# Mamba scan plus window attention on one core: B split into bfloat16 parts by way of memory, four early units in float32, 54 products with B on GpSimd

**Profiler page.** The page is one execution under the profiler, slowest core; times in us unless marked ns, Lnnn a source line. Parts: engine busy times, 40 slices in busy tenths (PEclk is TensorE's granted clock), DMA queues, the critical chain, the costliest instruction groups (busy, mean ns, idle before and its releaser), DMA issues. The chain is left out here.

```text
span 1094.4 us, 9566 instructions
## 1 busy us (share of the span) xinstructions
PE 1010.2 (92%) x3234; PEld 365.6 (33%) x3234; DVE 895.0 (82%) x588; ACT 531.4 (49%) x557; POOL 889.4 (81%) x362
## 2 busy tenths in 40 slices
PE   7899999999999998999996979899999999999568
PEld 2233333333333332333332323323333333333122
DVE  1299999989999998999999999800587798989982
ACT  5766757876775774667666646120303013011212
POOL 0089999989998999899989999500498989999990
PEclk9989999989999998999999999979999999999679
DMA  3345667646676665765556875276786897956102
GB/s 92 120 161 177 224 190 181 188 162 207 213 195 179 193 233 171 192 195 182 190 201 182 202 229 209 70 184 96 159 131 119 148 161 134 170 91 83 37 0 82
DMA packets 115872, 173.25 MB, mean 158 GB/s; under 512 B 64506, under 2 KB 77536, under 8 KB 115824
## 3 DMA queue, kind: packets, MB, share of 16 engines
q1 hardware_dynamic: 112368, 165.66, 58.4%
q10 hardware_dynamic: 3456, 6.99, 2.2%
HBM read 147.91 MB, written 11.23 MB: 145 GB/s over the span
## 5 line engine op out<-in xcount | busy, mean ns | idle before, releaser
L723 POOL TENSOR_TENSOR hc<-h,c_rep 128x1024 f32<-128x1024 f32 x191 | 446.7, 2358 | 34.3 <-DVE h L776 31.0
L776 DVE TENSOR_TENSOR_SCAN h<-a,bu 128x1024 f32<-128x1024 f32 x192 | 434.6, 2281 | 14.7 <-issue 0.9
L455 PE MATMUL y_ps<-hc,ident 128*128 128x512 f32 x768 | 372.7, 610 | 10.1 <-POOL hc L723 9.3
L611 ACT ACTIVATE a<-dt,a_neg 128x1024 f32<-128x1024 f32 x192 | 217.8, 1145 | 120.1 <-DVE h L776 119.6
L455 PEld LDWEIGHTS y_ps<-hc,ident 128*128 128x128 f32 x768 | 141.8, 191 | 207.9 <-issue 175.3
L1265 POOL TENSOR_TENSOR prod_p<-vw,at 128x3584 f32<-128x3584 f32 x18 | 130.4, 7244 | 82.4 <-ACT at L1220 81.1
L763 DVE TENSOR_TENSOR bu<-bu,u 128x1024 f32<-128x1024 f32 x145 | 175.6, 1211 | 17.4 <-PE bu L425 17.3
L733 POOL TENSOR_TENSOR b_rep<-b_rep,u 128x1024 f32<-128x1024 f32 x47 | 110.8, 2357 | 48.4 <-DMA b_rep<-bc_d 48.4
L1120 PE MATMUL sc_ps<-x,w_up 128*64 128x480 f32 (+3 forms) x672 | 142.2, 574 | 0.0
L1120 PE MATMUL sc_ps<-x,w_low 96*64 96x480 f32 (+6 forms) x672 | 136.5, 556 | 0.0
L1208 ACT ACTIVATE sc<-sc_ps,rel 128x512 f32<-128x512 f32 x24 | 16.5, 688 | 223.6 <-PE sc_ps L1120 223.6
(11 more groups left out here) (130 smaller groups left out, 823.2 us busy)
## 6 DMA issues: line engine op xcount, KB each, us to landing
c_rep<-bc_d SPq DMA_DIRECT2D x128, 512.0 KB, 4.0
c_rep<-bc_d SPq DMA_DIRECT2D x128, 256.0 KB, 4.1
b_rep<-bc_d SPq DMA_DIRECT2D x32, 512.0 KB, 5.3
vw<-v_d SPq DMA_DIRECT2D x24, 532.0 KB, 8.5
x<-qk SPq DMA_DIRECT2D x66, 140.0 KB, 4.5
b_rep<-bc_d SPq DMA_DIRECT2D x30, 256.0 KB, 5.1
scores_d<-sc ACTq DMA_DIRECT2D x48, 98.0 KB
at<-scores_d SPq DMA_DIRECT2D x48, 98.0 KB, 4.7
```

The lines of the kernel that those rows point to most:

```text
L455: mm = pe.matmul(y_ps[:, cols(th)], ident[:, :], hc[:, k % HC_RING, cols(th)], start=(n == 0 and d == 0), stop=(n == N_ST - 1))
L611: nc.scalar.activation(a[:, k % A_RING, :], dt[:, tile % 2, :], ACT.Exp, scale=a_neg[:, kind_of(tile), n:n + 1]).then_inc(exp_done, 1)
L723: nc.gpsimd.tensor_tensor(hc[:, k % HC_RING, :], h[:, k % H_RING, :], c_rep[:, k % C_RING, :], ALU.mult).then_inc(hc_done, 1)
L776: nc.vector.tensor_tensor_scan(scan_order(h[:, k % H_RING, :], d), scan_order(a[:, k % A_RING, :], d), scan_order(bu[:, k % 2, :], d), 0.0 ...
```

**Starting point.**

| | before |
|---|---|
| median of 3 runs | 1096.44 us |
| the profiled execution: its time, its span | 1097.0 us, 1094.4 us |
| busy over the span: TensorE, VectorE, GpSimd, ScalarE | 1010.2, 895.0, 889.4, 531.4 us |
| scan on VectorE | 192 x 2281 ns |
| product with C on GpSimd | 191 x 2358 ns |
| first scan starts | 52.04 us |

**Computes.**

```python
dbl = xr @ W_xproj                      # 6 columns for dt, 16 for B, 16 for C
dt = softplus(dbl[..., :6] @ W_dt + b_dt)
Bm, Cm = dbl[..., 6:22], dbl[..., 22:38]
A = -exp(A_log)                         # 192 channels x 16 states
def step(h, inp):                       # over 1024 positions
    dt_t, B_t, C_t, x_t = inp
    h = exp(dt_t[:, :, None] * A) * h + (dt_t * x_t)[:, :, None] * B_t[:, None, :]
    return h, einsum('ben,bn->be', h, C_t)
```

**Modification.** The operand W_xproj holds B and C once instead of three times, so dbc has 38 rows and not 102. After a sequence's B and C are stored to memory, ScalarE fetches B back as 128 partitions of 128 columns (16 states by 8 blocks), the three parts are made there by ScalarE and GpSimd, stored to a scratch in memory and loaded into st as 48 rows. These five steps stand 2, 4, 5, 6 and 8 units behind the end of the xp job. Units 0 to 3 don't use the parts: they spread B of float32 straight from dbc, and TensorE does them ahead of and between the conv jobs of tile 1. The first sequence is split on ScalarE and GpSimd too. The list of units whose product with B is GpSimd's grows from 47 to 54. Two conv jobs and one xp job in the table stand one unit earlier.

```diff
@@ -20,7 +20,8 @@
 PAIR_ROWS = E_HI
 LN_EPS = 1e-5
 A_RING, H_RING, HC_RING, C_RING, SUM_LAG = 4, 4, 4, 4, 3
-ROWS = 3 * 2 * N_ST + RANK
+ROWS = 2 * N_ST + RANK
+B_ROWS, B_COLS = 3 * N_ST, L // 8
 LOADS = [4, 7, 12, 8]
 
 
...
@@ -75,7 +77,7 @@
     (57, "var", 3, 0), (58, "var", 3, 1), (60, "conv", 6, 0), (63, "conv", 6, 1), (68, "dt", 5, 0), (68, "dt", 5, 1),
     (70, "conv", 7, 0), (73, "conv", 7, 1), (78, "z", 1, 0), (79, "z", 1, 1),
     (81, "xp", 2, 0, 0), (83, "xp", 2, 0, 1), (86, "dt", 6, 0), (86, "dt", 6, 1),
-    (88, "z", 2, 0), (89, "z", 2, 1), (91, "conv", 8, 0), (94, "conv", 8, 1), (99, "xp", 3, 0, 0), (101, "xp", 3, 0, 1),
+    (88, "z", 2, 0), (89, "z", 2, 1), (90, "conv", 8, 0), (93, "conv", 8, 1), (98, "xp", 3, 0, 0), (100, "xp", 3, 0, 1),
     (104, "dt", 7, 0), (104, "dt", 7, 1), (106, "out", 0, 0), (107, "out", 0, 1), (109, "out", 1, 0),
     (110, "out", 1, 1), (112, "conv", 9, 0), (115, "conv", 9, 1), (120, "dt", 8, 0), (120, "dt", 8, 1),
     (122, "conv", 10, 0), (125, "conv", 10, 1), (130, "xp", 2, 1, 0),
...
@@ -89,10 +91,11 @@
 DONE_AT = {p[1:]: p[0] + STEPS.get(p[1], 1) for p in PLAN}
 CONVS = [j[1] for j in JOBS if j[0] == "conv" and j[2] == 0]
 SEQS = [j[1:3] for j in JOBS if j[0] == "xp" and j[3] == 0]
-POOL_UNITS = (4, 7, 14, 17, 20, 23, 28, 33, 38, 45, 50, 57, 63, 66, 68, 73, 76, 79, 82, 84, 93, 97, 99, 102, 108, 111,
-              115, 118, 121, 126, 129, 132, 137, 144, 148, 157, 160, 162, 165, 170, 173, 176, 179, 182, 185, 187, 189)
+POOL_UNITS = (4, 6, 8, 14, 17, 20, 23, 26, 31, 35, 38, 44, 48, 51, 58, 62, 65, 67, 73, 76, 79, 82, 84, 88, 93, 96, 98,
+              101, 104, 109, 111, 114, 117, 121, 126, 129, 132, 135, 141, 144, 147, 150, 156, 160, 162, 165, 170, 173,
+              176, 178, 181, 184, 187, 189)
 B_RING, B_AHEAD, B_LOAD = 2, 4, 4
-MID_LAG, LOWEST_LAG = 5, 6
+SPLIT_LAGS = (2, 4, 5, 6, 8)
 
 
 def groups_of(b):
...
@@ -414,16 +421,24 @@
                 if k >= UNITS or k in POOL_UNITS:
                     return
                 tile, n = divmod(k, N_ST)
-                if k == first_product(tile):
+                if k == 0:
+                    left(pe, J("xp", 0, 0, 1))
+                if k == (first_product(tile) if tile else min(set(range(EARLY_UNITS, N_ST)) - set(POOL_UNITS))):
                     for s in tile_seqs(tile):
-                        pe.wait_ge(st_done, SEQS.index(s) + 1)
+                        pe.wait_ge(st_done, 16 * (SEQS.index(s) + 1))
                 if k >= 2:
                     pe.wait_ge(scanned, k - 1)
+                if k < EARLY_UNITS:
+                    for th in range(2):
+                        mm = pe.matmul(bu[:, k % 2, cols(th)], pick_f[0:N_ST, n:n + 1].to_broadcast([N_ST, 128]),
+                                       dbc[0:N_ST, 0, cols(th)], start=True, stop=True)
+                    mm.then_inc(spread, 1)
+                    return
                 for th in range(2):
                     for b, d in tile_seqs(tile):
                         rows = tile_rows(tile, b)
                         mm = pe.matmul(bu[rows, k % 2, cols(th)],
-                                       pick[:, n:n + 1].to_broadcast([ROWS - RANK, rows.stop - rows.start]),
+                                       pick[:, n:n + 1].to_broadcast([B_ROWS, rows.stop - rows.start]),
                                        st[:, seq_slot(b, d), cols(th)], start=True, stop=True)
                 mm.then_inc(spread, 1)
 
...
@@ -476,14 +491,17 @@
                     xp_job(0, 0, th, part)
             for th in range(2):
                 dt_job(0, th)
+            for k in range(2):
+                spread_b(k)
             for th in range(2):
                 for j in range(TAPS):
                     conv_job(1, th, j)
+                spread_b(2 + th)
             pe.wait_ge(set_up, 4)
-            spread_b(0)
             pe.wait_ge(loaded[3], 16 * LOADS[3])
             for k in range(UNITS):
-                spread_b(k + 1)
+                if k + 1 >= EARLY_UNITS:
+                    spread_b(k + 1)
                 front(k)
                 if k >= SUM_LAG:
                     sum_states(k - SUM_LAG)
...
@@ -542,23 +560,44 @@
                 slot = seq_slot(b, d)
                 if b >= 2 and th == 0:
                     act.wait_ge(c_stored[slot], 16)
-                    act.wait_ge(st_done, SEQS.index((b - 2, d)) + 1)
                     act.wait_ge(job_done, J("dt", tile_of("H", 0, d), 1))
                 leave(("xp", b, d, th), dbc[:, slot, cols(th)], bank("xp", b, d, th)[0:ROWS, :], ACT.Copy)
                 if th == 1:
                     left(act, J("xp", b, d, 1))
                     act.dma_start(bc_d[2 * b + d], dbc[0:2 * N_ST, slot, :]).then_inc(c_stored[slot], 16)
-                    if b >= 2:
-                        act.wait_ge(spread, products_before(N_ST * (tile_of("H", 0, d) + 1)))
-                    nc.scalar.activation(st[:, slot, :], dbc[0:ROWS - RANK, slot, :], ACT.Copy).then_inc(st_high, 1)
+
+            def fetch_b(b, d):
+
+                slot, i = seq_slot(b, d), SEQS.index((b, d))
+                act.wait_ge(c_stored[slot], 16 * (b // 2 + 1))
+                if i:
+                    act.wait_ge(b_low, i)
+                rows = bc_d[2 * b + d, 0:N_ST, :].rearrange("n (k c) -> (n k) c", c=B_COLS)
+                act.dma_start(b_left[:, :], rows).then_inc(b_back, 16)
+
+            def high(b, d):
+                i = SEQS.index((b, d))
+                act.wait_ge(b_back, 16 * (i + 1))
+                if i:
+                    act.wait_ge(parts_stored, 16 * i)
+                nc.scalar.activation(b_parts[:, 0, :], b_left[:, :], ACT.Copy).then_inc(b_high, 1)
 
             def middle(b, d):
+                act.wait_ge(b_rest, SEQS.index((b, d)) + 1)
+                nc.scalar.activation(b_parts[:, 1, :], b_left[:, :], ACT.Copy).then_inc(b_mid, 1)
+
+            def store_parts(b, d):
+                i = SEQS.index((b, d))
+                act.wait_ge(b_low, i + 1)
+                act.dma_start(st_d[i].rearrange("q n (k c) -> (n k) q c", c=B_COLS), b_parts[:, :, :])\
+                    .then_inc(parts_stored, 16)
+
+            def load_parts(b, d):
                 slot, i = seq_slot(b, d), SEQS.index((b, d))
-                act.wait_ge(st_rest, i + 1)
-                if i:
-                    act.wait_ge(st_done, i)
-                nc.scalar.activation(st[64:96, slot, :], dbc[64:96, slot, :], ACT.Copy).then_inc(st_mid, 1)
-                nc.scalar.activation(mid[0:32, :], dbc[0:32, slot, :], ACT.Copy).then_inc(st_mid, 1)
+                act.wait_ge(parts_stored, 16 * (i + 1))
+                if b >= 2:
+                    act.wait_ge(spread, products_before(N_ST * (tile_of("H", 0, d) + 1)))
+                act.dma_start(st[:, slot, :], st_d[i].rearrange("q n t -> (q n) t")).then_inc(st_done, 16)
 
             def dt_left(tile, th):
                 kind = kind_of(tile)
...
@@ -586,8 +625,10 @@
                             silu(job[0])
                     if done == k and name == "xp":
                         xp_left(*job)
-                    if done + MID_LAG == k and name == "xp" and job[2] == 1:
-                        middle(*job[0:2])
+                    if name == "xp" and job[2] == 1:
+                        for lag, step in zip(SPLIT_LAGS, (fetch_b, high, middle, store_parts, load_parts)):
+                            if done + lag == k:
+                                step(*job[0:2])
                     if done == k and name == "dt":
                         dt_left(*job)
                     if done == k and name == "cen":
...
@@ -657,17 +698,24 @@
                 xp_left(0, 0, th)
             for th in range(2):
                 dt_left(0, th)
+            fetch_b(0, 0)
+            act.wait_ge(set_up, 5)
+            decay(0)
+            high(0, 0)
+            decay(1)
             middle(0, 0)
-            act.wait_ge(set_up, 5)
-            for k in range(A_RING - 1):
-                decay(k)
-            for th in range(2):
-                conv_left(1, th)
+            decay(2)
+            store_parts(0, 0)
+            decay(3)
+            conv_left(1, 0)
+            load_parts(0, 0)
+            conv_left(1, 1)
             silu(1)
             for k in range(UNITS):
                 copy_y(k)
                 copy_b(k + 1)
-                decay(k + A_RING - 1)
+                if k:
+                    decay(k + A_RING - 1)
                 front(k)
 
         def scale_norm(engine, eng, b):
...
@@ -675,19 +723,15 @@
             engine.tensor_tensor(xn[:, b, PAD:PAD + L], xn[:, b, PAD:PAD + L], var[:, :], ALU.mult)\
                 .then_inc(scaled, 1)
 
-        def rest(engine, eng, i):
-            b, d = SEQS[i]
-            slot = seq_slot(b, d)
-            eng.wait_ge(st_high, i + 1)
-            eng.wait_ge(c_stored[slot], 16 * (b // 2 + 1))
```

(53 more changed lines are left out.)

**Effect.** Slower: a run takes 0.85% more time than it did.

The changed kernel takes 1102.72 us (median of 10 runs) where the kernel before takes 1095.22 us in the same comparison: a ratio of 1.0085 with a 95% interval of 1.0067 to 1.0104. It was forecast to be faster, and it is slower: by 7.5 us between the medians, by about 9 us by the ratio. The profiled execution took 1103.0 us, its span is 1101.0 us.

What follows compares the result with a forecast made beforehand. The prediction held that no engine bounds the scan stage alone, with TensorE, GpSimd and VectorE all nearly full. It summed 8.5 (products) + 3 (start) + 4 (stalls) = 15.5 us, to 1081 us, 1073 to 1089 in 8 of 10 cases.

Steps and rivals of the forecast that it cites:

- The change takes work from all three: Scan stage, 100 to 200 us: TensorE (98.36 us busy), GpSimd (97.00) and VectorE (94.68) would all lose work.
- VectorE's seven products, 8.5 us: Scan stage: seven more units lose their product on VectorE, 7 x 1.21 = 8.5 us, and GpSimd takes them.
- so the 8.5 us of VectorE can be had: Scan stage: GpSimd gains 16.5 us of products, loses 29.8 us of splits, nets about 9 us back, so has room.
- GpSimd's splits: Splits of B on GpSimd: 128 columns instead of 1024, so 2.13 / 8 = 0.27 us each, 4.3 us for sixteen.
- The start was to give 3 us: Start of the scans: first scan near 45 us instead of 52.04, but units 2 and 3 wait; 3 of 7 us remain.
- The 4 us for stalls at tile borders and long splits on GpSimd: Tile borders: early splits end a few TensorE and VectorE stalls, and GpSimd drops 2.1 us splits in between; 4 us.
- The way named to the other side: ScalarE waiting on memory round trips, late parts or GpSimd products behind loads: 2 to 3 us per sequence, 1101 us; slower 0.03.

**Why the prediction was wrong.**

The prediction was 1081 us, a gain of 15.5 us; measured was a loss of 7.5 us between the medians, about 9 by the ratio.

The main cause is a cost that the prediction's sum left out. The change has the spread of B, the matmul that copies one row of B to 128 partitions, contract over 48 rows instead of 96. Between matmuls over 96 and 128 rows a spread for a 128-row tile then costs TensorE 0.3 us more: from one spread to the next it took 3.01 us before and 3.31 us after, with the same work between. For the 86 of them I estimate 19 us of TensorE time: 52 pay 0.3 us, and the others, which stand before a job of 64 or fewer rows or columns, about 0.1. About 10 us of it are felt: with the rows padded by zeros from 48 to 96, and nothing else changed but the clearing of that buffer, the kernel took 1092.75 us instead of 1102.72, and TensorE's busy time fell from 1034.3 to 1015.3 us. The reverse shows it too: the kernel before with its spread cut from 96 to 64 rows took 1100.64 us against 1094.54.

The Trainium skill, page "TensorEngine Tiling (Array Packing)", section "Tiling Modes", lists modes of 128, 64 and 32 rows and says that changing the mode drains TensorE; its section "Overview" names a contraction of at most 64 as the case for the smaller ones. The traces agree as far as starts can tell. At 96 rows, beside sums of 128, the spread starts 0.43 us after the matmul ahead of it, the step between any two of the sums; at 48 and at 64 rows it starts after 0.525 us, the job behind it comes 0.09 us later as well, and that job's second record 0.1 us later again. Where the spread has 64 columns, in tiles of two sequences, the step into it was 0.52 us and the one out of it 0.31 us with 96 rows already, and its unit took 2.466 and 2.463 us. Where a matmul over 64 rows follows a spread, the step between them shrank from 0.31 to 0.22 us or less when the spread came down from 96 to 64 rows: it is the change of shape that costs, and not the small height.

Point by point:

- "The change takes work from all three" engines failed for TensorE, the busiest of them in the window that the prediction read (98.36 of 100 us). Its share was never priced. It lost ten small spreads (4.4 us) and gained 8 us of float32 spreads and 19 us through the lower matmul.
- VectorE's seven products, 8.5 us, did leave VectorE, but they weren't a gain. With the rows at 96, the kernel took 1092.75 us with 54 products on GpSimd and 1093.43 us with 47; with 48 rows 1102.72 and 1104.16 us, differences that the scatter of the runs covers. A wait for TensorE took their place: with padded rows VectorE waited 8.8 us for the spread with 47 products on GpSimd, and 16.2 us with 54. The step that failed is "so the 8.5 us of VectorE can be had": it looked only at whether GpSimd had room.
- GpSimd's splits were estimated at 0.27 us each, by columns alone, and took 0.43 us. Sixteen of them are 6.9 us instead of 4.3, a small miss.
- The start was to give 3 us. Unit 3's scan was forecast to end near 62 us; it started at 63.4. The first scan did start early (44.3 to 47.4 us in four executions with this start, against a forecast of 45, and 52.0 before), but the lead was gone by unit 16, which started at 111.0 us, or at 107.5 with the padded rows, against 105.8 before. So the term of +3 us came out as 2 to 5 us to the other side. The forecast followed VectorE and left out TensorE's queue: four float32 spreads kept TensorE 8.0 us, 2.0 us each, where a bfloat16 spread takes 0.44 us, and all that stands behind them, the conv of tile 1 first, moved back. The clock was lower there too, 0.84 from 50 to 100 us against 0.90 before, and the conv took 12.1 us instead of 8.83. With padded rows and the four spreads in their old order unit 16 started at 112.2 us. So the order isn't the cost. The float32 spreads and the lower clock are what is left, with the split's way through memory, but they were not tried apart, so this is argued and not shown.
- The 4 us for stalls at tile borders and long splits on GpSimd can't be told apart in the total. With padded rows it took 687.9 - 107.5 = 580.4 us from unit 16's scan to unit 191's, against 692.4 - 105.8 = 586.6 us before, so 6.2 us less for products, stalls and splits together, where six of the seven products (7.3 us) and the 4 us had been counted for that stretch; with padded rows and 47 products it took 691.3 - 109.0 = 582.3 us. But these are single executions: that with padded rows took 1089.35 us, 3.4 us under its median, and that of the kernel before 1097.0 us, 1.8 us over its own, so most of the 6.2 us can be scatter. By the medians the padded kernel gains only about 2 us in all.
- The way named to the other side, round trips through memory for which engines wait, was at most a small part of it. ScalarE waited 11.2 us in seven times for a part from GpSimd, 3.0 us at the longest, and 2.4 us once for the store to memory, and the first of these stayed with padded rows (11.5 us). VectorE's waits for ScalarE's copies rose from 0.8 to 6.8 us, but fell to 2.3 us as soon as the rows were padded. The loss came from a way that the prediction didn't name.

What stays open: how much of the 2 to 5 us by which unit 16 is late is the float32 spreads' and how much the clock's, and why only 4 to 6 us of 19 are felt in the kernel before but 10 of 19 in the changed one. The traces make it plausible that the changed kernel, with less work on VectorE and GpSimd, is held by TensorE for longer; no run isolates it.

**What to carry to other kernels.**

Price a change on the engine that is busiest in the stretch, before counting what it saves on the others; a saving of 8.5 us on the second busiest engine was worth 0.7 us here, where the first had no room. When a matmul's operand is cut down, look at the shapes of the matmuls around it: in a stream of matmuls of 96 to 128 rows a small one of 48 rows was dearer than one padded with zeros to 96, while beside one of 64 rows a low one was the cheaper. In a queue that runs in order, an early start bought with longer instructions can be paid back by everything behind them: here 5 to 8 us of lead at the first scan were gone by unit 16.

**What the runs showed of the hardware that was not expected.**

- A group of bfloat16 matmuls of 128 columns over 48 or 64 rows, between matmuls over 96 and 128 rows, takes 0.3 us more than the same over 96 rows (2.151 to 2.449 us, 3.010 to 3.310 us per unit). The cost shows in the starts of the neighbours as well: the job behind the spread took 0.97 us instead of 0.85.
- The cost lies at the change of shape: into conv matmuls of 64 columns the step was 0.31 us at 96 rows as at 48, and the unit grew by 0.10 us only (3.357 to 3.459); into an xp matmul over 64 rows the step fell from 0.31 us behind a spread of 96 rows to 0.22 us or less behind one of 64.
- For an operation of GpSimd on two tensors 128 columns took 0.43 us where 1024 took 2.13 us: an eighth of the columns, a fifth of the time.
